# Query, key and value projections from f16 halves instead of f32, from row 1 on, in a sine-attention and expert-FFN kernel

## The edit

From row 1 on, each projection is three f16 matmuls that accumulate in `r_ps`: high part of the row by high part of the weights, low by high, high by low. The row is scaled by 256 and the weights by 64. The copy out of PSUM at slot 2 now writes the high part in f16, and a new VectorE operation in the same slot (`rest_xt`) reads PSUM again and writes the low part; the query matmuls wait for it. The scaled copies of query and key take the scale back out; the value keeps it (its bias is scaled up to match) and the copy of the summed output takes it out. Once, in the beginning, GpSimd makes the high halves of the three weights and VectorE, in slot 4 of row 0, the low halves and the scaled bias. Row 0's own projections stay f32. The ring `x2_t` has 5 buffers instead of 6.

```diff
+S_XREST1 = 2   # (within the line of slots; S_COPYX1 = 2, S_Q = 3)
-TURNED = 6
+TURNED = 5
...
+        x1_t = xn_t[:, :].bitcast(F16)
+        w3_hi, w3_lo = (sb(n, [P, 3, DM], F16) for n in ("w3_hi", "w3_lo"))
...
-            def project_q(n, bank):
-                pe.wait_ge(xt_ready, n + 1)
-                pe.matmul(bank, wq_s[:, :], xn_t[:, :], start=True, stop=True).then_inc(q_done, 1)
+            def by_halves(which):
+                hi, lo = x1_t[:, 0:SEQ], x1_t[:, SEQ:2 * SEQ]
+                pe.matmul(r_ps[:, :], w3_hi[:, which, :], hi, start=True, stop=False)
+                pe.matmul(r_ps[:, :], w3_hi[:, which, :], lo, start=False, stop=False)
+                return pe.matmul(r_ps[:, :], w3_lo[:, which, :], hi, start=False, stop=True)
+
+            def project_q(n):
+                pe.wait_ge(xt_split, n)
+                if n == 1:
+                    pe.wait_ge(w3_split, 1)
+                by_halves(WQ).then_inc(q_done, 1)
...
-            def project_v(n, bank):
-                if n:
-                    pe.wait_ge(kf_ready, n + 1)
+            def project_v(n):
+                pe.wait_ge(kf_ready, n + 1)
                 for t in range(TT):
-                    mm = pe.matmul(bank[:, t * P:(t + 1) * P], xn_t[:, t * P:(t + 1) * P], wv_s[:, :],
+                    here = r_ps[:, t * P:(t + 1) * P]
+                    hi, lo = (x1_t[:, half * SEQ + t * P:half * SEQ + (t + 1) * P] for half in range(2))
+                    pe.matmul(here, hi, w3_hi[:, WV, :], start=True, stop=False)
+                    pe.matmul(here, hi, w3_lo[:, WV, :], start=False, stop=False)
+                    mm = pe.matmul(here, lo, w3_hi[:, WV, :], start=False, stop=True)
...
             def copy_xt(n):
                 dve.wait_ge(xt1_done, n + 1)
                 dve.wait_ge(v_done, n)
-                dve.tensor_copy(xn_t[:, :], r_ps[:, :]).then_inc(xt_ready, 1)
+                dve.tensor_scalar(x1_t[:, 0:SEQ], r_ps[:, :], XSCALE, None, ALU.mult).then_inc(xt_ready, 1)
+
+            def rest_xt(n):
+                dve.wait_ge(xt_ready, n + 1)
+                dve.scalar_tensor_tensor(out=x1_t[:, SEQ:2 * SEQ], in0=r_ps[:, :], scalar=XSCALE, in1=x1_t[:, 0:SEQ],
+                                         op0=ALU.mult, op1=ALU.subtract).then_inc(xt_split, 1)
+
+            def split_three():
+                dve.wait_ge(w3_hi_ready, 1)
+                for which, w in enumerate((wq_s, wk_s, wv_s)):
+                    ins = dve.scalar_tensor_tensor(out=w3_lo[:, which, :], in0=w[:, :], scalar=WSCALE, in1=w3_hi[:, which, :],
+                                                   op0=ALU.mult, op1=ALU.subtract)
+                ins.then_inc(w3_split, 1)
...
+                if a == 4:
+                    split_three()
+                    dve.wait_ge(v_ready, 1)
+                    dve.tensor_scalar(bv_s[:, :], bv_s[:, :], XSCALE * WSCALE, None, ALU.mult).then_inc(bias_scaled, 1)
                 if b in DVE_COPIES:
                     if ahead == S_COPYX1:
                         copy_xt(b + 1)
...
+                if b + 1 < ROWS and ahead == S_XREST1:
+                    rest_xt(b + 1)
...
+            for which, w in enumerate((wq_s, wk_s, wv_s)):
+                ins = pool.tensor_scalar(w3_hi[:, which, :], w[:, :], WSCALE, 1.0, ALU.mult, ALU.mult)
+            ins.then_inc(w3_hi_ready, 1)
             pool.wait_ge(ld_small, 48)
```

More of the change, by code:

```diff
@@ L51 @@
 DOWN_UNSCALE = 1.0 / (HSCALE * WSCALE)
+WQ, WK, WV = range(3)
 WCOLS = 2 * HID + CH * DM
@@ L65 @@
 TAIL_SUMS = {0: 14, 1: 15}
-S_XT1, S_COPYX1, S_Q, S_SCALEQ, S_K, S_SCALEK, S_V = 1, 2, 3, 4, 8, 9, 11
+S_XT1, S_COPYX1, S_XREST1, S_Q, S_SCALEQ, S_K, S_SCALEK, S_V = 1, 2, 2, 3, 4, 8, 9, 11
 S_QHI, S_QLO, S_KHI, S_KLO, S_PLACEV, S_KNEG = 5, 6, 10, 12, 13, 13
@@ L454, in sine_attention_moe_kernel @@
         res_ready = sem("res_ready")
-        xt1_done, xt_ready = sem("xt1_done"), sem("xt_ready")
+        xt1_done, xt_ready, xt_split = sem("xt1_done"), sem("xt_ready"), sem("xt_split")
+        w3_hi_ready, w3_split, bias_scaled = sem("w3_hi_ready"), sem("w3_split"), sem("bias_scaled")
         q_done, k_done, v_done = sem("q_done"), sem("k_done"), sem("v_done")
@@ L693, in xt1 @@
                 mm.then_inc(xt1_done, 1)
-            def project_q(n, bank):
-                pe.wait_ge(xt_ready, n + 1)
-                pe.matmul(bank, wq_s[:, :], xn_t[:, :], start=True, stop=True).then_inc(q_done, 1)
-            def project_k(n, bank):
-                if n:
-                    pe.wait_ge(qf_ready, n + 1)
+            def by_halves(which):
[3 more added lines that the diff above has]
+                return pe.matmul(r_ps[:, :], w3_lo[:, which, :], hi, start=False, stop=True)
@@ L702, in project_k @@
+            def project_q(n):
[3 more added lines that the diff above has]
+                by_halves(WQ).then_inc(q_done, 1)
+            def project_k(n):
+                pe.wait_ge(qf_ready, n + 1)
                 if n >= 2:
                     pe.wait_ge(x1_done, n - 1)
-                pe.matmul(bank, wk_s[:, :], xn_t[:, :], start=True, stop=True).then_inc(k_done, 1)
-            def project_v(n, bank):
-                if n:
-                    pe.wait_ge(kf_ready, n + 1)
+                by_halves(WK).then_inc(k_done, 1)
@@ L709, in project_v @@
+            def project_v(n):
+                pe.wait_ge(kf_ready, n + 1)
                 for t in range(TT):
-                    mm = pe.matmul(bank[:, t * P:(t + 1) * P], xn_t[:, t * P:(t + 1) * P], wv_s[:, :],
+                    here = r_ps[:, t * P:(t + 1) * P]
[3 more added lines that the diff above has]
+                    mm = pe.matmul(here, lo, w3_hi[:, WV, :], start=False, stop=True)
+                mm.then_inc(v_done, 1)
@@ L711, in project_v, with project_first @@
+            def project_first():
+                pe.wait_ge(xt_ready, 1)
+                pe.matmul(score[0][:, 0, :], wk_s[:, :], xn_t[:, :], start=True, stop=True).then_inc(k_done, 1)
+                pe.matmul(score[0][:, 1, :], wq_s[:, :], xn_t[:, :], start=True, stop=True).then_inc(q_done, 1)
+                pe.wait_ge(ld_wv, 16)
+                for t in range(TT):
+                    mm = pe.matmul(score[1][:, 0, t * P:(t + 1) * P], xn_t[:, t * P:(t + 1) * P], wv_s[:, :],
                                    start=True, stop=True)
@@ L925, in _ @@
             pe.wait_ge(ld_qk, 64)
[L926 to L930, removed]
+            project_first()
             pe.wait_ge(puts_ready, 1)
@@ L973, in _ @@
                     if ahead == S_Q:
-                        project_q(b + 1, r_ps[:, :])
+                        project_q(b + 1)
                     if ahead == S_K:
-                        project_k(b + 1, r_ps[:, :])
+                        project_k(b + 1)
                     if ahead == S_V:
-                        project_v(b + 1, r_ps[:, :])
+                        project_v(b + 1)
                 if 1 <= b < ROWS:
@@ L998, in copy_xt @@
                     act.wait_ge(v_done, n)
-                act.activation(xn_t[:, :], r_ps[:, :], ACT.Copy).then_inc(xt_ready, 1)
+                if n == 0:
+                    act.activation(xn_t[:, :], r_ps[:, :], ACT.Copy).then_inc(xt_ready, 1)
+                else:
+                    act.activation(x1_t[:, 0:SEQ], r_ps[:, :], ACT.Copy, scale=XSCALE).then_inc(xt_ready, 1)
             def scale_q(n, bank):
@@ L1004, in scale_q @@
                     act.wait_ge(q_split, n)
-                act.activation(qf[:, :], bank, ACT.Identity, bias=bqs[:, 0:1], scale=float(QSCALE)).then_inc(qf_ready, 1)
+                act.activation(qf[:, :], bank, ACT.Identity, bias=bqs[:, 0:1], scale=float(QSCALE) * (UNSCALE if n else 1.0)).then_inc(qf_ready, 1)
             def scale_k(n, bank):
@@ L1010, in scale_k @@
                     act.wait_ge(k_split, n)
-                act.activation(kf[:, :], bank, ACT.Identity, bias=bks[:, 0:1], scale=KSCALE).then_inc(kf_ready, 1)
+                act.activation(kf[:, :], bank, ACT.Identity, bias=bks[:, 0:1], scale=KSCALE * (UNSCALE if n else 1.0)).then_inc(kf_ready, 1)
             def sine(b, u):
@@ L1024, in copy_o @@
                     act.wait_ge(y_done, j)
-                act.activation(o_t[:, :], o_ps[:, :], ACT.Copy).then_inc(o_ready, 1)
+                act.activation(o_t[:, :], o_ps[:, :], ACT.Copy, scale=UNSCALE if j else 1.0).then_inc(o_ready, 1)
             def copy_x2(j):
@@ L1120, in scale_q @@
                 dve.wait_ge(bias_ready, 2)
-                dve.tensor_scalar(qf[:, :], r_ps[:, :], float(QSCALE), bqs[:, 0:1], ALU.mult, ALU.add).then_inc(qf_ready, 1)
+                dve.tensor_scalar(qf[:, :], r_ps[:, :], float(QSCALE) * UNSCALE, bqs[:, 0:1], ALU.mult, ALU.add).then_inc(qf_ready, 1)
             def scale_k(n):
@@ L1126, in scale_k @@
                 dve.wait_ge(bias_ready, 2)
-                dve.tensor_scalar(kf[:, :], r_ps[:, :], KSCALE, bks[:, 0:1], ALU.mult, ALU.add).then_inc(kf_ready, 1)
```

(10 more changed lines are left out.)

## The computation

```python
def attention(x, Wq, bq, Wk, bk, Wv, bv, Wo, bo):          # x (8, 512, 128), 16 heads, D_K = 8
    def proj(W, b):
        y = jnp.einsum('bsd,ed->bse', x, W) + b
        return y.reshape(B, S, NUM_HEADS, D_K).transpose(0, 2, 1, 3)
    Q, K, V = proj(Wq, bq), proj(Wk, bk), proj(Wv, bv)
    logits = jnp.einsum('bhqd,bhkd->bhqk', Q, K) / sqrt(D_K)
    attn = jnp.sin(30.0 * logits)
    out = jnp.einsum('bhqk,bhkd->bhqd', attn, V)
    out = out.transpose(0, 2, 1, 3).reshape(B, S, D_MODEL)
    return jnp.einsum('bsd,ed->bse', out, Wo) + bo

x = x + attention(layernorm(x), ...)
n = layernorm(x)
# _expert(x, Wg, Wu, Wd) = silu(x @ Wg.T) * (x @ Wu.T) @ Wd.T
x = x + shared_expert(n) + sum(cw[..., e:e+1] * _expert(n, Wg[e], Wu[e], Wd[e]) for e in range(8))
# cw: sigmoid scores of the two best experts of each token, else 0
```

## Baseline

| | |
|---|---|
| median of 3 runs | 456.32 us (455.53 to 457.02) |
| span of the profiled execution | 454.0 us |
| TensorE matmul busy | 416.0 us, 92% |
| ScalarE busy | 337.6 us, 74% |
| VectorE busy | 293.5 us, 65% |
| GpSimd busy | 236.4 us, 52% |
| chain that ended last | TensorE 63%, VectorE 14%, issue 9%, ScalarE 7% |

### Its profile

How to read it: one execution, slowest core, us unless ns; L and a number is a source line. 1 busy time by engine, 2 the same in 40 slices (tenths; PEclk the granted TensorE clock), 3 DMA queues, 4 the chain that set the end, 5 groups by cost and what they waited for, 6 DMA issues and landing times.

```text
span 454.0 us, 12398 instructions
## 1 busy us (share of the span) xinstructions
PE 416.0 (92%) x4432; PEld 219.5 (48%) x4432; DVE 293.5 (65%) x999; ACT 337.6 (74%) x470; POOL 236.4 (52%) x308
## 2 busy tenths in 40 slices
PE   2899989999999899999999999999999989999971
PEld 1322223433423355555454445545454578998861
DVE  6878487555636254758675558785466467667894
ACT  1577968988989977788868887778788656764450
POOL 5251452211187232324877585416685778678841
PEclk9999999999999999999999999999999999999995
DMA  6027769926507523783255625982112246751221
GB/s 180 1 85 223 159 208 276 258 74 183 96 29 202 174 61 89 174 205 66 82 148 174 147 65 146 219 162 70 54 45 62 57 103 154 154 146 43 71 58 36
DMA packets 82187, 56.07 MB, mean 123 GB/s; under 512 B 28752, under 2 KB 76496, under 8 KB 82128
## 3 DMA queue, kind: packets, MB, share of 16 engines
q1 hardware_dynamic: 77824, 47.74, 41.1%
q0 software_dynamic: 3584, 7.35, 6.1%
q10 hardware_dynamic: 720, 0.20, 0.2%
HBM read 22.62 MB, written 27.13 MB: 110 GB/s over the span
## 4 chain that ended last, share of the span: by engine, by line
PE 63%; DVE 14%; issue 9%; ACT 7%; DMA 2%; POOL 2%; SPq 1%; DVEq 0%; ACTq 0%; POOLq 0%
PE o_ps L754 19%; PE score L741 10%; ACT attn L1018 4%; PE tile_ps L881 4%; PE tile_ps L883 4%; PE tile_ps L882 4%; PE tile_ps L906 3%; DVE hid L1351 2%; PE r_ps L767 2%; DVE x_all L1397 2%; DMA y_back<-in_wd 2%; PE r_ps L704 2%; PE tile_ps L908 2%; PE tile_ps L907 2%; DVE w_lo L1227 1%
## 5 line engine op out<-in xcount | busy, mean ns | idle before, releaser
L1018 ACT ACTIVATE attn<-score 128x1024 f32<-128x1024 f32 x237 | 231.8, 1031 | 21.1 <-PE score L741 20.7
L1576 POOL TENSOR_TENSOR hid_lo<-hid,hid_hi 128x256 f16<-128x256 f32 (+1 forms) x94 | 71.8, 764 | 127.6 <-DVE hid_hi L1359 116.3
L754 PE MATMUL o_ps<-attn,vals 128*32 128x512 f32 x1024 | 136.4, 604 | 0.8 <-ACT o_t L1025 0.5
L741 PE MATMUL score<-queries,keys 64*128 64x512 f16 x474 | 76.3, 382 | 4.8 <-ACT attn L1018 3.7
L1351 DVE SCALAR_TENSOR_TENSOR hid<-tile_ps,gate 128x256 f32<-128x256 f32 (+1 forms) x88 | 40.4, 460 | 49.2 <-ACT gate L1039 47.6
L1039 ACT ACTIVATE gate<-tile_ps 128x256 f32<-128x256 f32 (+1 forms) x88 | 36.3, 412 | 35.1 <-PE tile_ps L883 34.0
L881 PE MATMUL tile_ps<-xt,w_hi 128*128 128x128 f16 x244 | 43.7, 219 | 2.1 <-DMA xt<-x_sorted 1.4
L754 PEld LDWEIGHTS o_ps<-attn,vals 128*32 128x32 f32 x1024 | 20.2, 108 | 48.9 <-issue 47.9
L1044 ACT ACTIVATE hid_hi<-hid 128x512 f16<-128x512 f32 (+1 forms) x38 | 23.1, 607 | 27.8 <-DVE hid L1351 27.8
L882 PE MATMUL tile_ps<-xt,w_hi 128*128 128x128 f16 x244 | 43.7, 219 | 0.0
L883 PE MATMUL tile_ps<-xt,w_lo 128*128 128x128 f16 x244 | 43.7, 219 | 0.0
(11 more groups left out here) (226 smaller groups left out, 992.9 us busy)
## 6 DMA issues: line engine op xcount, KB each, us to landing
q_four<-q_parts SPq DMA_DIRECT2D x14, 256.0 KB
queries<-q_four SPq DMA_DIRECT2D x14, 256.0 KB
k_four<-k_minus SPq DMA_DIRECT2D x14, 256.0 KB
keys<-k_four SPq DMA_DIRECT2D x14, 256.0 KB
y_sorted<-y_sb SPq DMA_DIRECT2D x52, 64.0 KB
x_sorted<-zeros SPq DMA_DIRECT2D x2, 1472.0 KB, 9.0
queries<-q_three SPq DMA_DIRECT2D x14, 192.0 KB
keys<-k_three SPq DMA_DIRECT2D x14, 192.0 KB
```

The costliest lines, as they stand in the source:

```text
L741: mm = pe.matmul(sets[which][:, i, :], keys[b % 2][rows, 2 * j + h, kt * P:(kt + 1) * P], queries[b % 2][rows, 2 * j + h, :], start=True, ...
L754: mm = pe.matmul(o_ps[32 * i:32 * i + 32, :], vals[b % 2][:, kt, h:h + 32], attn[k % RING][:, i, :], start=(k == 0), stop=(k == UNITS - 1))
L1018: act.activation(attn[k % RING][:, 2 * (u % 2):2 * (u % 2) + 2, :], sets[SCORE_SET[b * SLOTS + u][0]][:, :, :], ACT.Sin, scale=SIN_SCALE). ...
L1576: pool.tensor_tensor(cells(hid_lo, d), cells(hid, d), cells(hid_hi, d), ALU.subtract).then_inc(lo_by_pool, 1)
```

## Forecast, written ahead of the run

TensorE was taken to bound the kernel where the change acts, ScalarE a close second in the first third. 6.6 - 0.6 - 1.8 - 0.8 = 3.4 us gained, giving 453.2 us, range 449.8 to 457.2.

## On the chip

Change in run time: +0.39%.

The change made the kernel slightly slower: 458.58 us median (456.58 to 459.96, 26 runs) against 456.42 us of the kernel before (26 runs beside them). The ratio is 1.0039, 95% interval 1.0028 to 1.0051. Forecast were 453.2 us, in a range of 449.8 to 457.2.

The account below looks back on a forecast made before the run.

Parts of the forecast that it names:

- The step that failed: VectorE ahead of row 1's copy: three low halves of the weights and the bias take 1.2 us once, perhaps 0.8 felt.
- The gain by the f16 products: TensorE's query, key and value matmuls: 0.3, 0.3 and 0.35 us less, 0.95 us a row, 6.6 us over seven rows.
- The price of the low part: VectorE's added read of PSUM delays query matmuls: 0.6 us each in the first three rows, 0.6 over four late rows.
- The rival: Extra VectorE work where TensorE waits delays feed-forward reads too: each row loses over 1.3 us, 458.5 us; chance of slower 0.17.

## Review

### Why the prediction was wrong, and what of it was right

The change made the query, key and value projections three f16 matmuls each instead of one f32, from row 1 on. The forecast was 453.2 us, 3.4 us faster; measured were 458.58 against 456.42 us, 2.2 us slower. The main cause is the one-time preparation of the weights, which stands in VectorE's queue ahead of row 1's first copy. Put into the kernel before by itself, with the projections left f32, it made that kernel 3.1 us slower (459.20 against 456.08 us). Taken out of that place in the changed kernel, and done some 13 us earlier in idle time, it left the kernel 3.8 us faster than the change as made (454.77 us; 3.5 us, if each is set against the kernel before as timed beside it), which is faster than before by 0.35%.

**The step that failed: "Once, 1.2 us for the three low halves of the weights and the bias ... perhaps 0.8 us of it felt."** The prediction had the three low halves and the bias stand ahead of row 1's copy on VectorE for 1.2 us. The place was right and the size wrong, in two ways.

- The work took 3.1 us, not 1.2. Two of its three operations lasted 1.36 and 1.35 us, as long as GpSimd's additions that ran beside them (2.56 us for two). With those additions made to wait, the same operations took 0.28 us each, TensorE's wait fell from 3.55 to 1.22 us and the kernel from 458.58 to 455.23 us. They read two operands from SBUF, and so does the addition. The prediction priced them by the mean of such operations in the kernel before, 0.317 us; that mean of 54 hides its own slow members. Ahead of row 2's copy six such halves, with one addition of GpSimd beside them, took 2.8 us before the change, and 1.3 us in the run in which that addition was held back. The Trainium skill, "SBUF — State Buffer", section "SBUF: two separate sides", says that GpSimd and a VectorE operation with two SBUF inputs share a pair of ports under an exclusive lock, so that the later one waits out the other's whole instruction. By that rule, the trace agrees: 1.36 and 1.35 us against 1.28 us for one addition.
- Nearly all of it was felt. TensorE had no wait before row 1's query matmul in the trace of before, and that matmul began 0.25 us after the copy that it reads had ended; so nearly all that is put ahead of that copy on VectorE reaches it. Forecast were 0.8 us for the preparation and 0.6 for the low part; TensorE waited 3.55 us, and 0.85 with the preparation done early: 2.7 us of the 3.1 were felt.

The six halves ahead of row 2's copy in the kernel before, VectorE's, and GpSimd's addition beside them:

```profile
55.60 2.82 DVE L1227 SCALAR_TENSOR_TENSOR w_lo<-y_back,w_hi 128x128 f16<-128x128 f32 x6 [2.69 <-POOL w_hi L1571]
...
55.53 1.27 POOL L1566 TENSOR_TENSOR x_all<-x_all,bo_s 128x512 f32<-128x512 f32 x1
```

**Not in the sum: the clock.** The prediction's sum has no term for it. Behind the wait of 3.55 us TensorE's granted clock was 0.63 from 28 to 32 us, where it was 1.00 before; at the lower of its two levels (1.2 of 2.4 GHz) one sum of values took 1.94 us instead of 1.06, the next scores and sum 1.04 and 1.32 instead of 0.61 and 1.06. That is 1.6 us of longer matmuls, a part of which only fills time in which TensorE had waited for ScalarE. The Trainium skill, "TensorE: Matmul & The Clock Gate", section "What's actually happening", says that the array's full rate depends on how busy it has recently been; the trace agrees in this place: 0.63 behind 3.55 us without a matmul, 1.00 from 36 us on. What this share was worth in time wasn't measured by a run.

**The gain by the f16 products was right.** Forecast were 0.95 us a row. From start to start the query's matmuls fell from 1.06 or 1.01 us to 0.75, the key's from 1.06 or 0.96 to 0.75 or 0.66, the value's from 1.09 or 1.04 to 0.78: 0.83 to 0.93 us a row, 6.2 us in all (four rows at 0.93, three at 0.83), where 6.6 were forecast. It was on the path: between the start of row 3 and the last sine the changed kernel gains 2.3 us on the kernel before.

**The price of the low part was right as a sum, not row by row.** Forecast were 0.6 us in each of rows 1 to 3, since TensorE already waits for VectorE's copy there, and 0.6 in the last four rows together, 2.4 in all. Leaving the low part out, with the preparation early in both, brought 454.77 down to 452.22 us, 2.55. But of those three TensorE waited in the kernel before only ahead of row 2's matmul, 1.62 us. With the low part its waits before the query matmuls of rows 1, 2 and 4 were each longer by 0.7 us or a little more (row 2: 2.83 against 2.10 us; row 4: 1.12 against 0.40), and row 3 had none either way. That the sum came out so close is partly luck.

**The rival met the time, not the mechanism.** It had VectorE's new work push TensorE back to 458.5 us, near what was measured, but by over 1.3 us in each row. Slots 0 to 8 of row 0 alone lose 4.0 us, and from there to the end 3.1 are won back. Its time came out by luck.

**What stays open.** The two measured terms, 6.2 gained and 2.55 lost, would leave the kernel 3.6 us faster with the preparation out of the way; it is 1.3 (454.77 against 456.08 beside it; 1.6 by the ratio of 0.9965). Without the low part, too, only 3.9 of the 6.2 us are gained (452.22 against 456.08). In the profile with the preparation early the missing part lies in row 1, where TensorE waits 2.83 us for VectorE (1.62 in the kernel before) and its clock then stands at 0.57 for 4 us; slots 4 to 8 of that row take 1.8 us more than before. An attempt to take that wait away, by holding GpSimd's addition back, shortened it to 1.19 us, but made another one of 4.1 us and the kernel slower (458.65 us). So this share was seen in traces and was not proved by a time. How often the clock falls in runs that weren't profiled is not known.

### What to carry to other kernels

A one-time stage is not cheap because it runs once: look where its engine's next result is awaited, and put it into time in which that engine is idle (here 3.5 to 3.8 us for moving six small operations). Price an operation by its neighbours in time and not by its mean: here a VectorE operation with two SBUF operands, 0.28 us alone, took 1.36 us beside a GpSimd addition of 1.28 us. And before you hold an engine back to relieve another, follow all that stands behind it in its queue: here a wait meant to win 2 us cost 4.

### What the runs showed of the hardware that was not expected

- The clock does not follow the length of a single wait. It fell behind 3.55 us (0.63 from 28 to 32 us, row 0), behind 2.83 and 0.54 us (0.57 from 62 to 66 us, row 1, preparation early), behind 2.72 us (0.50 from 62 to 64 us, row 1, GpSimd's first two additions held back) and behind 2.10 and 0.54 us (0.50 from 62 to 64 us, row 1, preparation early and no low part). It stayed at 1.00 behind 2.60 and 0.54 us in row 1 of the changed kernel, and behind 2.59 us in row 0 of the kernel before with the preparation added.
- GpSimd's conversions (one SBUF operand, 0.3 us each) beside VectorE's six halves stretched them less than its addition did: six took 1.83 us, where 1.30 were undisturbed, against 2.83 beside one addition.
